# Four layers of a graph network: all rows by GpSimd's gathers, and ring slots given back by VectorE's additions

## What was changed

No tile is fetched row by row; every tile of every pass is gathered by GpSimd. The table of places that the fetches needed, its transfers and the two extra pairs of slots go. Where GpSimd waits before it reuses slots, it waits for the additions of the tiles that held them (s_ad, s_ad0, s_ab) in place of their sums (s_mm, s_mm0, s_mb).

```diff
-FETCH_EVERY = 80
...
         def gathered(k, q):
-            return sum(t not in fetched_in(k) for t in range(4 * q, min(4 * q + 4, ROW_TILES[k])))
+            return min(4, ROW_TILES[k] - 4 * q)
...
-        def fetch(e, k, tiles, table):
-
-            regs, flat = [], table.rearrange("n d -> (n d)").bitcast(U8)
-            for i, t in enumerate(tiles):
-                s, _, place = fetched(k, t)
-                row, col = divmod(place_row(k, t), NTB)
-                if i >= 2:
-                    t2 = tiles[i - 2] if k < TYPED else last_step(tiles[i - 2])
-                    e.wait_ge(s_mm, fours_before[k] + t2 // 4 + 1)
-                for r in range(128):
...
-                        e.load(regs, WTAB[1 + row:2 + row, col * 128 + r:col * 128 + r + 16], bass_reorder=False)
-                    b = e.snap(regs[r % 16], donate=True, min_val=0, max_val=512 * (table.shape[0] - 1))
-                    e.dma_start(place[r:r + 1, :].bitcast(U8), flat[bass.ds(b, 512)].rearrange("(a b) -> a b", a=1)).then_inc(s, 16)
...
-                    if t in fetched_in(i):
-                        s_fetched, count, rows = fetched(i, t)
-                        t_.wait_ge(s_fetched, count)
...
             def gathers(i, table, idx):
-                n, base4 = ROW_TILES[i], fours_before[i]
+                n, base = ROW_TILES[i], before[i]
                 for t in range(n):
                     if i == TYPED and t >= 48 and t % 4 == 0:
-                        p.wait_ge(s_mm, base4 + (last_step(t + 3 - 64) if t >= 64 else t - 48) // 4 + 1)
+                        p.wait_ge(s_ad, base + (last_step(t + 3 - 64) if t >= 64 else t - 48) + 1)
                     elif i < TYPED and t >= SLOTS and t % 4 == 0:
-                        p.wait_ge(s_mm, base4 + (t - SLOTS) // 4 + 1)
-                    place = GT[:, slot_of(t), :] if i == TYPED else GD[:, t % SLOTS, :]
-                    if t not in fetched_in(i):
-                        p.indirect_dma_start(place, None, table, bass.IndirectOffsetOnAxis(ap=idx[:, t:t + 1], axis=0)
-                                             ).then_inc(s_ring[t // 4 % 12], 16)
+                        p.wait_ge(s_ad, base + t + 3 - SLOTS + 1)
+                    place = GT[:, t % 64, :] if i == TYPED else GD[:, t % SLOTS, :]
+                    p.indirect_dma_start(place, None, table, bass.IndirectOffsetOnAxis(ap=idx[:, t:t + 1], axis=0)
+                                         ).then_inc(s_ring[t // 4 % 12], 16)
...
                 if t % 4 == 0 and t >= SLOTS0:
-                    p.wait_ge(s_mm0, (t - SLOTS0) // 4 + 1)
+                    p.wait_ge(s_ad0, t + 3 - SLOTS0 + 1)
                     p.wait_ge(s_got, (t + 3 - SLOTS0) // GS + 1)
...
                 if t >= 48 and t % 4 == 0:
-                    p.wait_ge(s_mb, t // 2 - 22)
+                    p.wait_ge(s_ab, t - 44)
```

More of the change, by code:

```diff
@@ L139, in program @@
         KRD = dram("KRD", (NTB * 128, 128), BF16)
-        PLD = dram("PLD", (NTB * 12, 128), I32)
         (iW1, iW2, iW3, iEN, iRE, iGW, iSS, iNE, iED, iDA, iCO, iSE) = range(12)
@@ L203, in program @@
         s_out_t, s_out_v, s_out = sem("out_t"), sem("out_v"), sem("out_put")
-        s_pld = sem("row_places")
         def edges(ap):
@@ L264, in program @@
         GD = GR[:, 0:SLOTS * 128].rearrange("p (a d) -> p a d", d=128)
-        FROW = [GR[:, 4608:4736], RC[:, 0:128], GR[:, 4736:4864], RC[:, 128:256]]
-        FROW_MEAN = [RC[:, 2816:2944], RC[:, 2944:3072]]
         GT = ARENA[:, 0:73 * 128].rearrange("p (a d) -> p a d", d=128)
@@ L269, in program @@
         RST = RTI
-        TILE, SLOT, SLOTI = ST[:, 592:599], ST[:, 600:607], SI[:, 33:40]
+        TILE, SLOTI = ST[:, 592:599], SI[:, 33:40]
         LAST_OH = RA[:, 0:46 * 128].rearrange("p (a b) -> p a b", b=128)
-        PLACES = AD3[:, :, :].rearrange("p a b -> p (a b)").bitcast(I32)
         ACC = RA[:, 0:NW * WN]
@@ L367, in program @@
         ROW_TILES = (0, NT0, NT0, NT0, NT0, NL1, NTL, NTT)
[L369 to L373, removed]
@@ L375, in fetched_in @@
-        def fetched_in(k):
-            return [t for tiles in FETCH.get(k, ()) for t in tiles]
-        def gathered(k, q):
-            return sum(t not in fetched_in(k) for t in range(4 * q, min(4 * q + 4, ROW_TILES[k])))
[L382 to L393, removed]
+        def gathered(k, q):
+            return min(4, ROW_TILES[k] - 4 * q)
@@ L395, in last_step @@
         def last_step(t):
             return t + NTL - NTT
[L399 to L407, removed]
@@ L524, in _ @@
             v.memset(work2, 1.0).then_inc(prep.sem, prep.one())
-            v.memset(PLACES[:, 0:10 * NTB], 0).then_inc(prep.sem, prep.one())
             for b in range(1, NW):
@@ L778, in pos_b @@
                 v.tensor_tensor(POSI[:, 16 * c:16 * c + 16], RT2, DUMPC[:, 16 * c:16 * c + 16], ALU.add).then_inc(s_pos, 1)
[L780 to L786, removed]
             pos_a(0)
@@ L849, in slot_table @@
                 own_done(late)
[L850 to L861, removed]
+                v.tensor_scalar(SLOTI, SLOTI, 63, None, ALU.bitwise_and).then_inc(late.sem, late.one("slots"))
             def decode_late(dst_f, rows, sh, mask):
@@ L908, in _ @@
                     columns(I3C, (6, 7), 12)
-                    own_done(cols)
-                    row_places(TYPED, I3C, late.sem, late.one)
-                    late.at["typed_places"] = late.n
                     slot_table()
@@ L917, in _ @@
                     columns(IAC, (6, 7), 16)
-                    own_done(cols)
-                    row_places(MEAN, IAC, late.sem, late.one)
-                    late.at["mean_places"] = late.n
                     v.tensor_copy(DSTC, EXT[:, :, 1]).then_inc(late.sem, late.one("dst"))
@@ L960, in ordered_pass @@
                 v.wait_ge(s_ext, 3 * -(-NT0 // 4))
-                row_places(SUM0 + 1, IDX0, s_ext, lambda: 1)
             def sum_pass(i, acc, tab, key, weighted=False, own_terms=False, also=None):
@@ L1647, in sum_pass @@
                     rows = RG0[:, t % SLOTS0, 0:128] if i == SUM0 else GD[:, t % SLOTS, :]
-                    if t in fetched_in(i):
-                        s_fetched, count, rows = fetched(i, t)
-                        t_.wait_ge(s_fetched, count)
                     ramp = first_one_hot(t) if i == SUM0 else one_hot(t, wide)
                     if i == TYPED:
-                        w = window(t_, slots, SLOTTAB, t, 68)
+                        w = window(t_, slots, SLOTTAB, t, 64)
                         if t >= 784:
@@ L1986, in _ @@
                     a_.activation(ACC[:, a:b], PS[g % 4][:, 0:b - a], ACT.Tanh).then_inc(s_acc, 1)
[L1987 to L1990, removed]
             for g in range(13):
@@ L2118, in _ @@
                     turned(2, g - 1, HT)
-            a_.wait_ge(s_tab, TAB_PUT["n"])
-            fetch(a_, MEAN, ACT_MEAN, TAB2)
             for g in range(8):
@@ L2132, in _ @@
                 a_.activation(AG[:, a:b], PS[4 + g % 4][:, 0:b - a], ACT.Copy).then_inc(s_self, 1)
-            a_.wait_ge(s_tabm[0], 16 * 4)
-            a_.wait_ge(s_tabm[1], 16 * 3)
-            fetch(a_, TYPED, ACT_TYPED, TAB3)
         @block.gpsimd
@@ L2324, in _ @@
             s_.wait_ge(s_krd, 16)
[L2326 to L2331, removed]
-                s_.wait_ge(s_pld, done)
-                s_.dma_start(WTAB[1 + a // NTB:1 + a // NTB + n, :], PLD[a:a + NTB * n, :].rearrange("(n k) p -> n (k p)", k=NTB)).then_inc(
-                    s_pld, 16)
             def late_puts(c):
@@ L2347, in late_puts @@
                     s_.dma_start(SLOTTAB, TSL.rearrange("b p -> (b p)").rearrange("(a n) -> a n", a=1)).then_inc(s_wtab, 16)
-                    s_.wait_ge(late.sem, late.at["typed_places"])
-                    put_places(TYPED)
                 if c == 8:
@@ L2356, in late_puts @@
                 elif c == 11:
-                    s_.wait_ge(late.sem, late.at["mean_places"])
-                    put_places(MEAN)
-                    load_places(PL_MEAN, 6, 32)
                     s_.wait_ge(cols.sem, 18)
@@ L2387, in put_rows @@
                 s_.dma_start(table.rearrange("(t p) d -> p t d", p=128)[:, k0:k1, :], src_v[:, k0:k1, :]).then_inc(s, 16)
-            s_.wait_ge(s_ext, 3 * -(-NT0 // 4) + 2)
-            put_places(SUM0 + 1)
-            load_places(PL_SRC, 4, 64)
             for layer in range(2):
@@ L2396, in _ @@
                     put_rows(TAB[layer + 1], HF, k0, k1, s_tab)
-                s_.wait_ge(s_pld, 80)
-                s_.wait_ge(s_tab, TAB_PUT[f"h{layer + 1}"])
-                fetch(s_, SUM0 + layer + 1, SP_TILES, TAB[layer + 1])
             for g in range(7):
@@ L2448, in _ @@
                 s_.dma_start(T3v[:, k0:k1, :], STAGE[g % 2][:, 0:k1 - k0, :]).then_inc(s_tabm[g % 2], 16)
-            s_.wait_ge(s_tabm[0], 16 * 4)
-            s_.wait_ge(s_tabm[1], 16 * 3)
-            fetch(s_, TYPED, SP_TYPED, TAB3)
             for g in range(6):
```

## The program it belongs to

```python
def _wgc_layer(h, W, rel_w, heads, rels, tails):      # layer 0, three times
    msg = rel_w[rels][:, None] * h[tails]
    agg = segment_sum(msg, heads) + h
    return tanh(agg @ W)
# layer 0 ends with a softmax over all edges:
out = segment_sum(softmax(e)[:, None] * x[tails], heads)
# layer 1: attention of 8 heads, softmax over the edges of each node
out = segment_sum(h[src] * alpha, dst) + bias
# layer 2: the mean of the neighbours and of the edge rows
out = segment_sum((x @ w_nei.T)[src] + edge_attr @ w_edge.T, dst) / deg
# layer 3: one of two matrices by the edge's type
msg = where(type == 0, Xs @ W_data.T + b_data, Xs @ W_control.T + b_control)
out = segment_sum(msg, dst) + X @ W_self.T + b_self
```

## Baseline

| | |
|---|---|
| time, median of 3 runs | 8033.09 us (8032.04 to 8039.93) |
| span of the profiled execution | 9643.7 us |
| busy: PE / DVE / ACT / POOL | 4811.4 / 5168.3 / 1742.1 / 5806.8 us |
| share of the span | 50% / 54% / 18% / 60% |
| software DMA queue (the gathers) | 181216 packets, 378.30 MB |
| hardware DMA queue of the largest count | 315066 packets, 202.79 MB |

### Profiler output for the unedited kernel

The page is one execution under the profiler, slowest core; times in us unless marked ns, Lnnn a source line. Parts: engine busy times, 40 slices in busy tenths (PEclk is TensorE's granted clock), DMA queues, the critical chain, the costliest instruction groups (busy, mean ns, idle before and its releaser), DMA issues. The chain is left out here.

```text
span 9643.7 us, 103197 instructions
## 1 busy us (share of the span) xinstructions
PE 4811.4 (50%) x18494; PEld 3700.9 (38%) x18494; DVE 5168.3 (54%) x18154; ACT 1742.1 (18%) x5242; POOL 5806.8 (60%) x6089
## 2 busy tenths in 40 slices
PE   2333359544444444445555546767645555633223
PEld 2233247433333233333333335555445545532223
DVE  5645459555544455455767766666644444443333
ACT  3222237200000000003455433333300000100000
POOL 5666679665555565554666646666456666256555
PEclk8666579776777667666676665555567777755555
DMA  3322235211112111111111122222133333211111
GB/s 87 70 67 70 68 89 142 75 44 43 43 42 50 42 43 43 42 41 49 47 47 47 47 58 70 70 70 72 53 85 89 90 89 91 62 42 44 40 41 49
DMA packets 509932, 591.27 MB, mean 61 GB/s; under 512 B 134139, under 2 KB 402275, under 8 KB 509268
## 3 DMA queue, kind: packets, MB, share of 16 engines
q0 software_dynamic: 181216, 378.30, 14.1%
q1 hardware_dynamic: 315066, 202.79, 7.4%
q10 hardware_dynamic: 13002, 3.54, 0.2%
HBM read 496.25 MB, written 88.30 MB: 61 GB/s over the span
## 5 line engine op out<-in xcount | busy, mean ns | idle before, releaser
L2238 POOL DMA_INDIRECT ARENA<-TAB,ARENA x1572 | 1492.6, 949 | 1088.8 <-issue 434.5
L1658 PE MATMUL PS<-RB,ARENA 128*128 128x256 f32 x4796 | 1471.8, 469 | 1317.0 <-issue 1014.0
L1658 PEld LDWEIGHTS PS<-RB,ARENA 128*128 128x128 f32 x4796 | 1092.9, 237 | 1693.0 <-issue 1190.2
L995 DVE TENSOR_TENSOR RA<-RA,PS 128x256 f32 x1612 | 666.8, 414 | 1223.7 <-remote 751.1
L2238 POOL DMA_INDIRECT ARENA<-TABN,IDX x820 | 777.1, 948 | 554.8 <-issue 218.7
L2238 POOL DMA_INDIRECT ARENA<-TABM,RC x764 | 724.0, 948 | 634.5 <-issue 212.6
L2217 POOL DMA_INDIRECT ROWD<-RB,ARENA x830 | 831.6, 1002 | 439.6 <-issue 256.1
L2251 POOL DMA_INDIRECT ARENA<-TABQ,ARENA x806 | 762.4, 946 | 486.9 <-issue 226.6
L995 DVE TENSOR_TENSOR RB<-RB,PS 128x128 f32 x1660 | 468.1, 282 | 745.6 <-remote 495.1
L978 DVE TENSOR_SCALAR RB<-IOTA,ARENA 128x256 f32<-128x256 f32 x1612 | 713.1, 443 | 101.2 <-ACT RA L1986 43.4
L2260 POOL DMA_INDIRECT ARENA<-TABG,IDX x560 | 544.4, 972 | 340.8 <-issue 150.0
(11 more groups left out here) (449 smaller groups left out, 10564.2 us busy)
## 6 DMA issues: line engine op xcount, KB each, us to landing
RC<-in_edge_attr_dram SPq DMA_DIRECT2D x830, 64.0 KB
ARENA<-ROWD SPq DMA_DIRECT2D x201, 264.0 KB
RB<-KRD SPq DMA_DIRECT2D x52, 512.0 KB
RA<-KRD SPq DMA_DIRECT2D x52, 512.0 KB
ARENA<-TAB,ARENA POOLq DMA_INDIRECT x1572
ARENA<-TAB SPq DMA_DIRECT2D x1280, 0.5 KB
ARENA<-TAB ACTq DMA_DIRECT2D x1280, 0.5 KB
RC<-TAB ACTq DMA_DIRECT2D x1280, 0.5 KB
```

The lines of the kernel that those rows point to most:

```text
L995: v.tensor_tensor(sl, sl, sums_of(k, weighted), ALU.add).then_inc(s_ad, 1)
L1658: m = t_.matmul(sums_of(t, wide), rows, ramp, start=True, stop=True)
L2238: p.indirect_dma_start(place, None, table, bass.IndirectOffsetOnAxis(ap=idx[:, t:t + 1], axis=0)).then_inc(s_ring[t // 4 % 12], 16)
```

## A guess before measuring

The prediction took GpSimd's issue rate of gathers, 1.25 us a tile, as the bound. It summed 8033 + 85 - 10 + 5 = 8113 us and predicted 8110 us, range 8035 to 8165.

## Measured

Run time went up by 0.95%.

The changed kernel takes 8113.72 us (median of 4 runs, 8107.11 to 8120.98), the kernel before 8035.76 us (4 runs). The ratio is 1.0095, interval 1.0081 to 1.0109: 78 us slower.

What follows compares the result with a forecast made beforehand.

Steps and rivals of the forecast that it cites:

- GpSimd is the bound, 1.25 us a tile: Relation passes (mean, typed): GpSimd's issue rate bounds, gather 0.947 us plus 0.30 us; VectorE needs 0.41 + 0.41 us a tile.
- +85 us for 68 gathers: On GpSimd: the 68 tiles formerly fetched row by row add 1.25 us each, 85 us more.
- The fetches are hidden: SyncE and ScalarE queues: row fetches hidden, or nearly, in timed runs; the profiled 124 us per 128 rows taken as slowed.
- the strongest way to the other side: Fetches also set the pace in timed runs; TensorE gains more than GpSimd loses, about 7950 us; chance of faster 0.17.
- -10 us for TensorE's waits for fetched tiles: On TensorE: its waits for fetched tiles go away with the fetches, 10 us deducted.
- +5 us for waiting for the additions, all in the attention passes: Both attention passes: slots freed later, additions eight steps behind sums, VectorE about 70% busy; 5 us added.
- No cost of the waits in the four other passes: Four passes: waiting for additions is free, as rings hold 36 to 64 tiles, 45 us of gathers at the least.

## Looking back

### Why the prediction was right

The main cause: GpSimd's rate of issuing gathers bounds the passes, and the change puts 68 more gathers on it. With the row-by-row fetches taken away and the old waits kept, the kernel took 8100.4 us against 8034.1, 66 us of the measured 78. The forecast was 8110 us and slower; it came out at 8113.7. The mechanism was right. That the sum, 8113, came so close is luck in part, as two of its terms were wrong in opposite directions.

- **GpSimd is the bound, 1.25 us a tile.** Right. The gather is 0.944 us with 0.30 us behind it, and between two kernels with the old waits that differ by the 68 gathers the relation, mean and typed passes grew by 51.7, 13.5 and 20.8 us, 1.26 us a gather. Half of the fetches taken away cost 48 us (34 to 58) for 35 gathers. VectorE's two operations, which the prediction put at 0.41 us each, take 0.45 and 0.41 us on average in a relation pass; their sum is still well under 1.25.
- **+85 us for 68 gathers.** Right in size: 86.0 us in that pair of traces (75.6 in the pair with the new waits), and 83 us by the times of two kernels that differ by them: 8100.4 us with all tiles gathered and the old waits, 8018.3 with the 68 tiles brought by nobody and the fetches' transfers of places ahead of the first table taken out as well.
- **The fetches are hidden.** Right, and shown: with the 68 tiles brought by nobody the time stays, ratio 1.0001 (0.9992 to 1.0010). The prediction read 124 us for a fetch of 128 rows from an execution that was 1600 us too long, and supposed that the row rate was slowed with the rest. In an execution of normal length it is 51 us, against some 98 us between two of an engine's tiles. The supposition was right, and nothing ahead of the result had shown it. Had the 124 us been trusted, they would have made the fetches the bound and the change faster, the strongest way to the other side that was named.
- **-10 us for TensorE's waits for fetched tiles.** This step failed. There are no such waits to win back: with all fetches kept and the execution of normal length, the trace shows nobody waiting for a fetched row. What the change does give back was not in the sum at all: about 18 us at the start of the first gathering pass, where two transfers of the fetches' places (which row of the table each fetch reads) stood ahead of the stores of the table's rows on SyncE's queue. The second waits 15 us for the first; taking both away from the kernel with the tiles brought by nobody made it 18 us faster, and GpSimd's wait for the table fell from 71.8 to 56.1 us.
- **+5 us for waiting for the additions, all in the attention passes.** The place was right for the softmax pass, and the size too small. The changed kernel stands 13 us above the one with all waits old; the new waits on the kernel before cost 8 us (0 to 14); the trace finds 7.7 us in the softmax pass (1016.7 against 1009.0), and with the old wait back there 9.6 us (1007.1). But it isn't a running cost of additions eight steps late: it is one stop of 10.7 us, where the ring of 36 is full for the first time and VectorE's additions have not begun (the first one starts 7 us into the stop). From then on GpSimd runs through this pass without a stop of over 1 us. In the pass of layer 1 the new wait costs nothing (1069.8 and 1069.4 us).
- **No cost of the waits in the four other passes.** Right but for 1.4 us in the typed pass (994.0 against 992.6), which stops twice when its ring fills. The relation and the mean passes are no longer with the new waits (2043.7 against 2048.8, 1036.1 against 1037.3). The few us between 8 and 13 for all waits are within what the runs resolve, and stay open.

So 85 - 18 + 8 to 13 makes 75 to 80 us, where the prediction had 85 - 10 + 5 = 80: the give-back was 8 us larger than the deduction and came from another place, and the waits cost 3 to 8 us more than was added.

### What to carry to other kernels

Where an engine's rate of issuing indirect DMAs is the bound, as here, count the issues: each one moved to an idle queue was worth its full interval, as long as the other queue brings its tile within the interval between two of them (51 us of 98 here). Look at what such a helper needs before it can start, and keep those transfers behind the ones that the bound engine waits for. Here a later release of a ring's slots cost at the first reuse, when the additions had not begun; look for one long wait there before reckoning with a loss for every tile. And put the span of a profiled execution beside the timed runs before taking a duration from it.

### What the runs showed of the hardware

- SyncE issues a row fetch with an address from a register every 0.40 us, loads of the registers included, and ScalarE every 0.42 us; the issue itself is 228 and 235 ns of that. The fetches beside them did not slow the gathers: these had a median of 945 ns with the fetches and 944 ns without them.
- One profiled execution was 20% longer than all timed ones of its kernel. In it gathers stayed at 947 ns, but the engines had common gaps (from 2743.2 to 2745.8 us, for one, none of TensorE, VectorE, ScalarE and GpSimd was busy), and 128 row fetches on SyncE took 124 us in place of 51. Another kernel with the same fetches was profiled at its normal length, so what lengthened that execution was not found.
- The Trainium skill (Perfetto Trace Analysis, DMA Optimizations) advises to balance DMAs over the engines that can issue them where the generation of descriptors is the bottleneck. The runs agree for indirect gathers too, each replaced by 128 plain DMAs: with 40 of the relation passes' 1612 tiles fetched by SyncE and ScalarE, these passes took 1997.9 us, and with all tiles gathered 2043.7 us, both with the new waits.
